# A decoder kernel with its engines' orders in a table: batched mLSTM scores, sums of experts in PSUM

## The chip, the cores and the metric

The kernel runs on all 8 cores of one Trainium2 chip, each with its own share of the batch and no exchange between them. A core has TensorE (PE, matmuls into PSUM; PEld is its loading of stationary operands), VectorE (DVE), ScalarE (ACT), GpSimd (POOL) and SyncE (SP), each with a queue of its own that is worked off strictly in order; they meet through semaphores. The metric is the device time of the slowest core in microseconds.

## The reference, cut to what matters

A core has 16 rows of 64 tokens with 128 features in float32, that is 8 tiles of 128 tokens.

```python
x = x + _L0_attn_ref(_layernorm(x), ...)              # linear attention, 16 heads of 8, rope, relu
x = x + _L0_xattn_ref(_layernorm(x), ctx, ctx, ...)   # mLSTM cell, 8 heads of 16
x = x + _L0_ffn_ref(_layernorm(x), ...)               # 8 gated experts, top 2, and two shared ones
x = x + _L1_attn_ref(_layernorm(x), ...)              # causal softmax attention, 16 heads of 8
x = x + _L1_xattn_ref(_layernorm(x), ctx, ctx, ...)   # softmax attention over the context
x = x + _L1_ffn_ref(_layernorm(x), ...)               # 20 linear experts, top 2
return x

# mLSTM: decays and scores of one row
log_D = log_fg_mat + ig[:, None, :]
D_mat = jnp.exp(log_D - max_log_D)
qk = jnp.einsum('hsd,htd->hst', qh, kh) / np.sqrt(DH)
C = qk * D_mat
normalizer = jnp.maximum(jnp.abs(C.sum(axis=-1, keepdims=True)), jnp.exp(-max_log_D))

# linear experts: one of 20
y = y + g_e[:, None] * (xf @ We_e + be_e)
```

## The kernel before, in words

A core's 8 tiles of 128 tokens are worked on in N = 4 groups of TG = 2 tiles; a tile holds two rows of 64 tokens, so a group has NB = 4 rows. Seven stages follow one another and overlap: `linear_attention` (la), `mlstm` (ml), `router` r0, `silu_experts` (se), `softmax_attentions` (at, first four groups causal, then four over the context), `router` r1 and `linear_experts` (le). Every stage gives each engine a function of a tick t; the main program runs through the ticks and in each through the stages, and so writes every engine's queue. Which step of which group is due in a tick comes from constants (a group every so many ticks, each step at a lag), and from `start`, the first tick of every stage.

In `mlstm` a row r of the batch has its own tick: `pe` issues two matmuls on zeros (IDLE = 2), the scores of four head pairs at L530, the exponent of the decay at L531 and L532 in the same bank; ScalarE takes the exponential (L474), VectorE the product (L607), and TensorE the values (L546). Four PSUM banks rotate over the rows. The gates' scans (L640 to L660) lie on 8 partitions with 256 columns, GpSimd masks queries (L459) and makes one factor of the exponent (L449).

`g.idle.work` (L57 to L62) issues such matmuls on a tile of zeros; their result is never read. They stand ahead of many steps, among them ahead of each half pair's transposes in attention. Half a pair is four of the eight score tiles of 128 tokens: scores (L1197) into two banks, maximum and difference on VectorE (L1311, L1315), exponential on ScalarE (L1135), four transposes (L1178), a copy (L1140) and eight matmuls with the values (L1249).

In `linear_experts` a tile has five matmuls of 512 columns (L1413, four experts each). Three of the results are multiplied with the gates by VectorE (L1469), two by ScalarE (L1401, 128 columns at a time), GpSimd adds the five products (L1436 to L1450), VectorE folds the 512 columns to 128 (L1484, L1486), adds the bias matmul (L1491) and x (L1493). For the last two tiles VectorE takes part of GpSimd's sums. SyncE stores a group when its x is done.

The steps of the prediction touch `Idle.work`, `mlstm` (`pe`, `act`, `pool`, `dve`), `softmax_attentions.pe` and its base (L1337), and all of `linear_experts`.

## Time and profile before

| | us |
|---|---|
| median of 3 runs | 327.43 (325.15 to 328.0) |
| the profiled execution | 321.96 |
| its span, slowest core | 319.2 (cores 316.1 to 319.2) |
| TensorE busy, matmul records | 288.9 |
| VectorE busy | 228.3 |
| ScalarE busy | 166.0 |
| GpSimd busy | 104.9 |

The profile is of one execution, on its slowest core, core 4. Busy time of TensorE is the union of matmul records, each of which holds its own latency too, so that what a matmul occupies is better read from the starts of those behind it. A float32 matmul leaves two records, so a count of x16 is eight matmuls; a transpose leaves one. In a group, the last column is the engine's idle time ahead of the group and what ended it.

### The profile page before, as it was taken

What the parts mean: (1) busy time and instruction counts of PE and PEld (TensorE: products, weight loads), DVE (VectorE), ACT (ScalarE), POOL (GpSimd) and SP (SyncE); (2) the same over time, 40 slices, a digit from 0 to 9 for tenths busy, and PEclk for the clock granted to TensorE, in tenths of its full rate; (3) what the DMA queues carried; (4) which work ended last, traced back from release to release, by engine and by line L of the source; (5) the groups of instructions that cost most, each with busy time, mean ns of one, the idle gap of its engine ahead of it and who ended that gap; (6) DMA issues with size and microseconds to landing.
All of it is one profiled execution on the core that took longest, in us unless ns stands there. A gap on an engine that the chain in (4) does not pass through costs nothing.

```text
span 319.2 us, 5975 instructions; the slowest of 8 cores (316.1 to 319.2 us)
## 1 busy us (share of the span) xinstructions
PE 288.9 (90%) x2045; PEld 179.1 (56%) x2045; DVE 228.3 (72%) x644; ACT 166.0 (52%) x418; POOL 104.9 (33%) x148
## 2 busy tenths in 40 slices
PE   8697899999869899998988999999999999989691
PEld 3364445656647688774555667766756454434230
DVE  2577646794898756868779576487587359899966
ACT  3347546443276533323474675889757373638150
POOL 7444256734032000224404120222100073757460
PEclk9999999999979999999999999999998799999967
DMA  7995000000000000000000000000000000000000
GB/s 183 275 361 203 1 3 0 2 0 1 2 0 0 4 0 0 2 0 1 2 0 2 2 1 2 3 0 2 3 2 2 0 3 0 0 16 1 16 2 33
DMA packets 2290, 9.02 MB, mean 28 GB/s; under 512 B 260, under 2 KB 1284, under 8 KB 1836
## 3 DMA queue, kind: packets, MB, share of 16 engines
q1 hardware_dynamic: 1972, 7.98, 7.7%
q10 hardware_dynamic: 288, 0.66, 0.9%
q8 instruction: 16, 0.26, 0.4%
q14 instruction: 14, 0.11, 0.1%
HBM read 8.12 MB, written 0.52 MB: 27 GB/s over the span
## 4 chain that ended last, share of the span: by engine, by line
PE 56%; DVE 25%; DMA 6%; issue 6%; ACT 5%; SPq 1%; DVEq 0%; ACTq 0%
PE psum L62 8%; PE psum L918 7%; PE psum L1413 7%; DMA pack_late<-in_late 6%; PE psum L1249 4%; PE psum L1197 3%; PE psum L948 3%; PE psum L531 3%; PE psum L546 3%; PE psum L1178 2%; DVE at_nm L1311 2%; PE psum L530 2%; DVE le_prod L1469 2%; DVE r_pre L807 2%; DVE at_prob L1315 2%
## 5 line engine op out<-in xcount | busy, mean ns | idle before, releaser
L62 PE MATMUL psum<-idle_zeros 128*128 128x512 bf16 x185 | 55.8, 401 | 9.6 <-DVE se_rest L978 2.5
L1413 PE MATMUL psum<-pack_last,r_xT 128*128 128x512 f32 x80 | 42.8, 671 | 3.3 <-DVE le_prod L1469 3.0
L918 PE MATMUL psum<-r_xT,pack_late 128*128 128x256 f32 x128 | 33.3, 384 | 0.9 <-DVE se_hid L969 0.9
L62 PEld LDWEIGHTS psum<-idle_zeros 128*128 128x128 bf16 x185 | 17.2, 102 | 28.2 <-issue 7.3
L1413 PEld LDWEIGHTS psum<-pack_last,r_xT 128*128 128x128 f32 x80 | 15.6, 211 | 19.0 <-issue 13.7
L918 PEld LDWEIGHTS psum<-r_xT,pack_late 128*128 128x128 f32 x128 | 23.6, 193 | 4.2 <-DVE se_hid L969 1.3
L1135 ACT ACTIVATE at_prob<-at_prob 128x512 f32<-128x512 f32 x32 | 20.0, 626 | 8.9 <-DVE at_prob L1315 8.6
L1401 ACT ACTIVATE le_prod<-psum,r_rw 128x128 f32<-128x128 f32 x64 | 17.9, 368 | 13.0 <-DVE r_rw L799 9.5
L1436 POOL TENSOR_TENSOR le_acc<-le_prod 128x512 f32<-128x512 f32 x8 | 10.1, 1266 | 42.7 <-ACT le_prod L1401 27.1
L1140 ACT ACTIVATE at_pT<-psum 128x512 f32<-128x512 f32 x32 | 19.0, 593 | 8.8 <-PE psum L1178 8.6
L1469 DVE TENSOR_TENSOR le_prod<-psum,r_rw 128x512 f32<-128x512 f32 x24 | 16.2, 687 | 10.1 <-PE psum L1413 9.5
L1249 PEld LDWEIGHTS psum<-at_vB,at_pT 128*64 128x64 f32 x512 | 17.9, 140 | 9.8 <-issue 8.8
L1311 DVE TENSOR_REDUCE at_nm<-psum 128x8 f32<-128x512 f32 x32 | 21.7, 678 | 2.2 <-PE psum L1197 2.2
L1315 DVE TENSOR_TENSOR at_prob<-psum,at_nm 128x512 f32<-128x512 f32 x32 | 22.1, 691 | 1.1
L75 ACT ACT_TABLE_LOAD x17 | 21.8, 1283 | 1.9 <-POOL ln_eps L1634 1.6
L1197 PE MATMUL psum<-at_km,at_ra 32*64 32x256 f32 x256 | 21.1, 399 | 0.3 <-DVE at_prob L1315 0.3
L1249 PE MATMUL psum<-at_vB,at_pT 128*64 128x18 f32 x512 | 21.1, 216 | 0.0
L899 ACT ACTIVATE se_act_g<-psum 128x256 f32<-128x256 f32 x32 | 12.1, 381 | 16.1 <-PE psum L918 11.1
L1089 POOL TENSOR_TENSOR at_km<-at_ra,pack_late 128x256 f32<-128x256 f32 x16 | 9.7, 627 | 31.2 <-ACT at_ra L1129 30.8
L1178 PE MATMUL psum<-pack_first,at_prob 128*128 128x128 f32 x128 | 19.7, 277 | 0.0
L948 PE MATMUL psum<-se_hw,pack_late 128*128 128x256 f32 x64 | 19.1, 380 | 0.0
L975 DVE TENSOR_TENSOR se_hw<-psum,se_hid 128x256 f32<-128x256 f32 x32 | 13.5, 420 | 7.2 <-PE psum L948 6.8
(225 smaller groups left out, 588.1 us busy)
## 6 DMA issues: line engine op xcount, KB each, us to landing
pack_late<-in_late SPq DMA_DIRECT2D x1, 2924.0 KB, 20.5
pack_last<-in_last SPq DMA_DIRECT2D x1, 1400.5 KB, 23.9
ctx_rows<-in_ctx_rows SPq DMA_DIRECT2D x1, 1024.0 KB, 11.8
x<-in_x SPq DMA_DIRECT2D x4, 128.0 KB, 6.2
ctx_tokens<-in_ctx SPq DMA_DIRECT2D x1, 512.0 KB, 21.5
out<-x SPq DMA_DIRECT2D x4, 128.0 KB, 1.7
pack_mid<-in_mid SPq DMA_DIRECT2D x1, 431.0 KB, 7.5
pack_early<-in_early ACTq DMA_DIRECT2D x1, 392.0 KB, 6.7
```

The costliest lines, as they stand in the source:

```text
L62: pe.matmul(bank.ap, self.zeros[:, :], self.zeros[:, :].unsqueeze(1).to_broadcast([P, 4, P]), start=True, stop=True)
L75: act.preload_act_table_set(name)
L918: mm = pe.matmul(bank.ap[:, TOK * half:TOK * half + TOK], w1[:, half, unit, :], xT[:, TOK * k:TOK * k + TOK], start=True, stop=True)
L948: mm = pe.matmul(out_ps, w2[:, unit, :], hw[:, n % 2, :], start=(unit == 0), stop=(unit == UNITS - 1))
L1135: act.activation(p, p, ACT.Exp, scale=SCALE).then_inc(exp_done, 1)
L1178: mm = pe.transpose(pT_b.ap[:, P * c:P * c + P], prob[:, k % 2, gr, P * pr:P * pr + P], g.ident[:, :])
L1197: mm = pe.matmul(s_b[gr].ap[SEQ * i:SEQ * i + SEQ, 0:W], ra[f, u, 0, SEQ * b:SEQ * b + SEQ], km[f, u, b, :, :], start=not causal(j), stop= ...
L1249: mm = pe.matmul(o_ps[q, k % PPG, 2 * VW * n:2 * VW * n + 2 * VW], pT[:, k % 2, half, P * c + SEQ * i:P * c + SEQ * i + SEQ], vB[:, j % VB ...
L1311: dve.tensor_reduce(nm[:, k % 2, gs, :], scores(half), AX.X, ALU.max).then_inc(nm_done, 1)
L1315: dve.tensor_tensor(prob[:, k % 2, gs, :].rearrange("p g (m k) -> p g m k", m=M), scores(half), nm[:, k % 2, gs, :].unsqueeze(3).to_broadc ...
L1413: pe.matmul(bank.ap, xT[:, P * n:P * n + P], we[:, c, :], start=True, stop=True).then_inc(e_ready, 1)
L1469: dve.tensor_tensor(prod[:, n % 2, c, :].rearrange("p (e d) -> p e d", e=C), e_b(n, c).ap.rearrange("p (e d) -> p e d", e=C), rw[:, n, C * ...
```

## The change

Every engine's order is now given by a table, `STEPS`: for each stage, engine and step the ticks at which its instances are issued, all stages on one count of ticks; `due` picks those of a tick. The stages and what they compute are the same. The numbers of zeros are in the table too: 45 in all where there were 185, and 3 where there were 100 behind the mLSTM's last values. The stages' insides change as well:

- mLSTM: all four rows of a group are one step. Scores are 16 matmuls of 32 x 128 by 64 columns on row tiles; the exponent comes from three accumulating sets of four; one exponential of 128 x 1024 and one product of 128 x 1024 follow. The four banks are claimed for the whole group and left by the one product. Gates are 32 matmuls of 64 columns on column tiles, and all scans have 128 partitions and 64 columns. GpSimd masks keys in two products and makes both factors in one each; queries are not masked, and `argL` and `argR` (480 KB) are not loaded.
- Attention: scores, softmax and transposes stay in halves of a pair, that is of four tiles; values are issued once for a pair, 16 matmuls, behind both halves' copies. The base x * (1 + r) - mean * r moves from VectorE to ScalarE.
- Linear experts: VectorE multiplies 128 columns of a result and adds them to an accumulator in one instruction (96, where there were 24 products of 512 columns and the folds); ScalarE's 64 products are summed by 64 matmuls with the identity into the bank that holds the bias; one addition of 128 x 256 ends a group. GpSimd has no part. VectorE's results rotate over four banks, ScalarE's over two.

```diff
+STEPS = {
+    "la": {
+        "pe": {
+            "project": (1, 3, 7, 15),
...
+            "scores": (25, 34, 43, 50),
+            "values": (32, 35, 40, 42, 46, 47, 53, 55),
+            "floor_turn": (27, 36, 44, 51),
...
+        "at_turn": (0, 0, 0, 0, 0, 0, 0, 0, 0, 0, 0, 0, 0, 0, 0, 0, 0, 0, 0, 0, 0, 0, 1, 1, 0, 0, 0, 0, 0, 0, 0, 0),
+        "at_scores": (0, 0, 0, 0, 0, 0, 0, 0),
...
+def due(ticks, t):
+
+    return [n for n, at in enumerate(ticks) if at == t]
...
-        for r in only(t, ROWS):
-            j, u, b, bank = r // NB, r // NB % 2, r % NB, row_b[r % BANKS]
-            if r == 0:
-                g.idle.work(pe, bank, 8)
-            if b == 0:
-                pe.wait_ge(qG_done, HP * j + HP)
-                pe.wait_ge(kE_done, 2 * j + 2)
-                pe.wait_ge(argL_done, 2 * j + 2)
-                pe.wait_ge(argR_done, HP * j + HP)
-            g.idle.work(pe, bank, IDLE)
-            pe.matmul(s_ps[r % BANKS], kE[:, u, b, :, :], qG[:, u, :, SEQ * b:SEQ * b + SEQ], start=True, stop=True)
-            pe.matmul(e_ps[r % BANKS], argL[:, u, b, :, :], argR[:, u, b, :, :], start=True, stop=False)
-            pe.matmul(e_ps[r % BANKS], g.ident16[:, :], causal[:, :].unsqueeze(1).to_broadcast([P, HP, SEQ]),
-                      start=False, stop=True).then_inc(scores_ready, 1)
-            bank.left = (c_done, r + 1)
-        for r in only(t - VALUES, ROWS):
...
+        for j in due(on_pe["scores"], t):
+            u = j % 2
+            g.idle.work(pe, row_b[0], ZEROS["ml_scores"][j])
+            pe.wait_ge(kE_done, 2 * j + 2)
+            pe.wait_ge(qT_done, j + 1)
+            for b in range(NB):
+                row_b[b].claim(pe)
+            for b in range(NB):
+                for hp in range(HP):
+                    f = slice(2 * HD * hp, 2 * HD * hp + 2 * HD)
+                    pe.matmul(s_ps[hp][:, SEQ * b:SEQ * b + SEQ], kE[f, u, b, :, :], qT[f, u, SEQ * b:SEQ * b + SEQ],
+                              start=True, stop=True, tile_position=(2 * HD * hp, 0), skip_group_check=True)
+            for b in range(NB):
+                pe.matmul(e_ps[b], g.ident16[:, :], causal[:, :].unsqueeze(1).to_broadcast([P, HP, SEQ]),
+                          start=True, stop=False, skip_group_check=True)
+            pe.wait_ge(argL_done, j + 1)
+            for b in range(NB):
+                r = slice(GW * b, GW * b + GW)
+                pe.matmul(e_ps[b], argL[r, u, :, :], ones_hp[r, :, :], start=False, stop=False,
+                          tile_position=(GW * b, 0), skip_group_check=True)
+            pe.wait_ge(argR_done, j + 1)
+            for b in range(NB):
+                r = slice(GW * b, GW * b + GW)
+                mm = pe.matmul(e_ps[b], ones_h2[r, :, :], argR[r, u, :, :], start=False, stop=True,
+                               tile_position=(GW * b, 0), skip_group_check=True)
+            mm.then_inc(scores_ready, 1)
+            for b in range(NB):
+                row_b[b].left = (c_done, j + 1)
+        for n in due(on_pe["values"], t):
...
+            g.idle.work(pe, out_b[k], ZEROS["ml_values"][n])
+            pe.wait_ge(c_done, j + 1)
+            if k == 0:
                 pe.wait_ge(vB_done, 2 * j + 2)
-            if r % BPT == 0:
-                out_b[n % 2].claim(pe)
+            out_b[k].claim(pe)
             for hp in range(HP):
-                mm = pe.matmul(out_ps[n % 2][q, 2 * VW * hp:2 * VW * hp + 2 * VW], cT[:, r % BANKS, hp, :],
-                               vB[:, u, b, hp, :, :], start=True, stop=True)
+                for i in range(BPT):
+                    b = BPT * k + i
...
+            act.activation(dE[:, :, :, :].rearrange("p b h s -> p b (h s)"), e_all, ACT.Exp).then_inc(exps_done, 1)
...
+            dve.tensor_tensor(cT[:, :, :, :], s_all, dE[:, :, :, :].rearrange("p b h s -> p h b s"), ALU.mult).then_inc(c_done, 1)
...
-            g.idle.work(pe, pT_b, 1)
+        for k, half in halves(on_pe["turn"], t):
...
-        for k, half in halves(t, VALUES):
+        for k in due(on_pe["values"], t):
             j = k // PPG
-            pe.wait_ge(pT_done, 2 * k + half + 1)
-            if k % PPG == 0 and half == 0:
+            pe.wait_ge(pT_done, 2 * k + 2)
+            if k % PPG == 0:
                 pe.wait_ge(vB_done, j + 1)
...
+            for n in range(HB):
+                half, c = n // (HB // 2), n % (HB // 2)
...
-            mm.then_inc(pv_done, 1)
+            mm.then_inc(pv_done, 2)
...
+        for j in due(on_act["base"], t):
+            if causal(j):
+                act.wait_ge(r_step, 2 * j + 2)
+                act.wait_ge(an_done, TG * j + TG)
+                for k in range(TG):
+                    m = TG * j + k
+                    act.activation(g.x[:, m, :], g.x[:, m, :], ACT.Identity, bias=base[:, 1, k:k + 1],
+                                   scale=base[:, 0, k:k + 1]).then_inc(base_done, 1)
...
-    BY_ACT, BY_DVE = (1, 3), (0, 2, 4)
-    N = g.tiles
-    EARLY = 3
...
+        for n in due(on_pe["sums"], t):
+            j, i = n // NA, n % NA
+            for q in range(TG):
+                pe.wait_ge(act_prod, n * TG + q + 1)
+                for e in range(C):
+                    mm = pe.matmul(y_ps[:, q, :], g.ident[:, :], prod[:, j % 2, q, i, D * e:D * e + D],
+                                   start=False, stop=(i == NA - 1 and e == C - 1), skip_group_check=True)
+            if i == NA - 1:
+                mm.then_inc(y_ready, 1)
+                y_b.left = (x_new, j + 1)
...
-            pool.tensor_tensor(sum_, p[:, 0, :], p[:, 1, :], ALU.add).then_inc(acc_done, 4 if n == LAST else 1)
-            if n == LAST:
-                continue
-            pool.wait_ge(acc_done, n * 4 + 1)
-            pool.wait_ge(dve_prod, n * 3 + 2)
-            pool.tensor_tensor(sum_, sum_, p[:, 2, :], ALU.add).then_inc(acc_done, 1)
...
-                dve.tensor_tensor(prod[:, n % 2, c, :].rearrange("p (e d) -> p e d", e=C),
-                                  e_b(n, c).ap.rearrange("p (e d) -> p e d", e=C),
-                                  rw[:, n, C * c:C * c + C].unsqueeze(2).to_broadcast([P, C, D]), ALU.mult).then_inc(dve_prod, 1)
...
+            for e in range(C):
+                for q in range(TG):
+                    if e == 0:
+                        dve.wait_ge(dve_ready, n * TG + q + 1)
+                    if i or e:
+                        dve.wait_ge(acc_step, steps_before(j, i) + TG * e + q + 1 - TG)
+                    dve.scalar_tensor_tensor(out=acc[:, j % 2, q, :], in0=by_dve(j, i, q).ap[:, D * e:D * e + D],
+                                             scalar=rw[:, TG * j + q, C * c + e:C * c + e + 1],
+                                             in1=acc[:, j % 2, q, :] if i or e else g.x[:, TG * j + q, :],
+                                             op0=ALU.mult, op1=ALU.add).then_inc(acc_step, 1)
+        for j in due(on_dve["add"], t):
+            dve.wait_ge(acc_step, steps_before(j + 1, 0))
+            dve.wait_ge(y_ready, j + 1)
...
+            dve.tensor_tensor(g.x[:, TG * j:TG * j + TG, :], y_ps, acc[:, j % 2, :, :], ALU.add).then_inc(x_new, 1)
```

TensorE in the mLSTM, before: the first group's rows, from the zeros ahead of its first row (`kE` and `qG` are masked keys and queries, `argL` and `argR` the two factors of the decay's exponent, `ml_causal` the causal mask).

```order
L62 MATMUL psum<-idle_zeros 128x512 x10
L530 MATMUL psum<-ml_qG,ml_kE 128x256
L531 MATMUL psum<-ml_argR,ml_argL 128x256
L532 MATMUL psum<-ml_causal,ident 128x256
L565 MATMUL psum<-ml_qT,pack_mid 40x256
L566 MATMUL psum<-ml_kT,ml_wgc 40x256
L580 MATMUL psum<-pack_first,ctx_rows 128x64 x4
L62 MATMUL psum<-idle_zeros 128x512 x2
L530 MATMUL psum<-ml_qG,ml_kE 128x256
L531 MATMUL psum<-ml_argR,ml_argL 128x256
L532 MATMUL psum<-ml_causal,ident 128x256
L62 MATMUL psum<-idle_zeros 128x512 x2
```

The same place after the change, the first group's scores and what follows them.

```order
L725 MATMUL psum<-ml_qT,ml_kE 128x64 x16
L728 MATMUL psum<-ml_causal,ident 128x256 x4
L733 MATMUL psum<-pack_mid,ml_argL 128x256 x4
L738 MATMUL psum<-ml_argR,pack_mid 128x256 x4
L482 MATMUL psum<-la_kvm,la_qT 64x144 x4
L765 MATMUL psum<-pack_first,ml_floor 64x8 x4
L789 MATMUL psum<-pack_first,ml_q_tok 128x128 x2
L283 MATMUL psum<-idle_zeros 128x512 x2
L490 MATMUL psum<-pack_first,la_at 128x128 x2
```

What stood as four rows of the batch, each behind two zeros, is one block of 28 matmuls on tiles of the array; the group's `exp` and product follow on ScalarE and VectorE for all four rows at once.

TensorE in attention, in groups whose keys come from the context, before: transposes of `at_prob`, scores from `at_km` and `at_ra`, values from `at_vB` and `at_pT`.

```order
L1249 MATMUL psum<-at_vB,at_pT 64x18 x8
L62 MATMUL psum<-idle_zeros 128x512
L1178 MATMUL psum<-pack_first,at_prob 128x128 x4
L1197 MATMUL psum<-at_km,at_ra 64x256 x4
L1221 MATMUL psum<-pack_late,at_acT 128x128 x2
L1229 MATMUL psum<-at_acT,pack_late 128x256
L1230 MATMUL psum<-at_acT,pack_late 128x256
L1249 MATMUL psum<-at_vB,at_pT 64x18 x8
L62 MATMUL psum<-idle_zeros 128x512
L1178 MATMUL psum<-pack_first,at_prob 128x128 x4
L1197 MATMUL psum<-at_km,at_ra 64x256 x4
```

After the change, in the same stage.

```order
L1372 MATMUL psum<-pack_first,at_prob 128x128 x4
L1461 MATMUL psum<-pack_late,at_atT 128x128 x2
L1393 MATMUL psum<-at_km,at_ra 64x256 x8
L1372 MATMUL psum<-pack_first,at_prob 128x128 x4
L1425 MATMUL psum<-at_acT,pack_late 128x256
L1426 MATMUL psum<-at_acT,pack_late 128x256
L1372 MATMUL psum<-pack_first,at_prob 128x128 x4
L1417 MATMUL psum<-pack_late,at_acT 128x128 x2
L1445 MATMUL psum<-at_vB,at_pT 64x18 x16
L1393 MATMUL psum<-at_km,at_ra 64x256 x4
L1372 MATMUL psum<-pack_first,at_prob 128x128 x4
```

The zero ahead of each half pair's transposes is gone, and values stand as 16 matmuls of a pair where they were 8 of a half.

VectorE in the linear experts, before: all of one tile of 128 tokens (`le_prod` products from PSUM with the gates, `le_acc` GpSimd's sum, `le_part` its folds).

```order
L1469 TENSOR_TENSOR le_prod<-psum,r_rw 128x512 x2
L1484 TENSOR_TENSOR le_part<-le_acc 128x256
L1486 TENSOR_TENSOR le_part<-le_part 128x128
L1469 TENSOR_TENSOR le_prod<-psum,r_rw 128x512
L1491 TENSOR_TENSOR le_part<-psum,le_part 128x128
L1493 TENSOR_TENSOR x<-x,le_part 128x128
L1458 TENSOR_TENSOR le_prod<-le_prod 128x512
L1469 TENSOR_TENSOR le_prod<-psum,r_rw 128x512 x2
```

After the change, the last group of two tiles; and TensorE's rows of the same group, where `le_prod` is now an operand.

```order
L1640 SCALAR_TENSOR_TENSOR le_acc<-psum,r_rw,x 128x128 x2
L1640 SCALAR_TENSOR_TENSOR le_acc<-psum,r_rw,le_acc 128x128 x6
L1647 TENSOR_TENSOR x<-psum,le_acc 128x256
L1640 SCALAR_TENSOR_TENSOR le_acc<-psum,r_rw,le_acc 128x128 x16
L1647 TENSOR_TENSOR x<-psum,le_acc 128x256
```

```order
L1609 MATMUL psum<-pack_first,r_rw 20x128 x2
L1603 MATMUL psum<-pack_last,r_xT 128x512 x12
L1615 MATMUL psum<-pack_last,le_rwT 128x128 x2
L1621 MATMUL psum<-le_prod,pack_first 128x128 x16
L1603 MATMUL psum<-pack_last,r_xT 128x512 x2
L1609 MATMUL psum<-pack_first,r_rw 20x128 x2
L1603 MATMUL psum<-pack_last,r_xT 128x512 x2
L1615 MATMUL psum<-pack_last,le_rwT 128x128 x2
L1621 MATMUL psum<-le_prod,pack_first 128x128 x16
```

Products, folds and the sum on GpSimd have become fused products-and-sums of 128 columns on VectorE, and matmuls with the identity on TensorE.

## Rows read from the trace of the kernel before

**Rows 1.** The page's busy time by engine, and the costliest group of TensorE.
```profile
PE 288.9 (90%) x2045; PEld 179.1 (56%) x2045; DVE 228.3 (72%) x644; ACT 166.0 (52%) x418; POOL 104.9 (33%) x148
...
L62 PE MATMUL psum<-idle_zeros 128*128 128x512 bf16 x185 | 55.8, 401 | 9.6 <-DVE se_rest L978 2.5 <-ACT la_atT L283 2.2 <-ACT la_vo L307 1.6
```

**Rows 2.** Busy time by stretch: start:end length, then engines in order, TensorE's granted clock.
```profile
42.00:89.60 47.60, 45.73 (x292) 27.57 (x291) 33.90 (x117) 20.68 (x61) 21.45 (x36) 1.00 0.01 1
89.60:184.90 95.30, 88.56 (x593) 63.50 (x594) 70.70 (x217) 45.69 (x103) 19.80 (x32) 0.98 0.00 1
184.90:241.00 56.10, 53.72 (x676) 37.27 (x674) 37.61 (x86) 42.27 (x102) 7.83 (x13) 1.00 0.01 2
241.00:273.70 32.70, 31.53 (x197) 17.23 (x198) 23.35 (x68) 18.65 (x49) 11.41 (x10) 0.90 0.01 1
273.70:319.20 45.50, 34.62 (x98) 14.75 (x97) 38.08 (x87) 18.02 (x54) 24.64 (x19) 0.89 0.04 12
```

**Rows 3.** The mLSTM: first and last of 16 rows in the chain, and values' matmuls.
```profile
42.04 0.63 PE psum L531 x2
...
81.37 0.63 PE psum L531 x2
...
49.63 0.65 PE L546 MATMUL psum<-ml_vB,ml_cT 128*64 128x34 f32 x8
```

**Rows 4.** Groups by shape: exponentials, copies, products, scans, with the mean ns of one.
```profile
L1140 ACT ACTIVATE at_pT<-psum 128x512 f32<-128x512 f32 x32 | 19.0, 593 | 8.8 <-PE psum L1178 8.6
...
L1469 DVE TENSOR_TENSOR le_prod<-psum,r_rw 128x512 f32<-128x512 f32 x24 | 16.2, 687 | 10.1 <-PE psum L1413 9.5
...
L449 POOL TENSOR_TENSOR ml_argR<-ml_cm,pack_mid 8x256 f32<-8x256 f32 x16 | 10.1, 654 | 20.2 <-DVE ml_cm L656 20.2
...
L607 DVE TENSOR_TENSOR ml_cT<-psum,ml_dE 128x256 f32<-128x256 f32 x16 | 6.6, 412 | 6.0 <-ACT ml_dE L474 6.0
...
L474 ACT ACTIVATE ml_dE<-psum 128x256 f32<-128x256 f32 x16 | 6.1, 383 | 15.2 <-PE psum L532 15.1
...
L647 DVE TENSOR_TENSOR_SCAN ml_cs<-pack_mid,ml_f_min 8x256 f32<-8x256 f32 x4 | 2.7, 678 | 0.1
```

**Rows 5.** TensorE's timeline in attention: start us, length us, engine, line, what, count of records.
```profile
215.87 0.38 PE L62 MATMUL psum<-idle_zeros 128*128 128x512 bf16 x1
216.08 0.60 PE L1178 MATMUL psum<-pack_first,at_prob 128*128 128x128 f32 x4
216.61 0.66 PE L1197 MATMUL psum<-at_km,at_ra 32*64 32x256 f32 x8
217.20 0.65 PE L1249 MATMUL psum<-at_vB,at_pT 128*64 128x18 f32 x16
218.22 0.39 PE L62 MATMUL psum<-idle_zeros 128*128 128x512 bf16 x1 [0.37 <-ACT at_pT L1140]
```

**Rows 6.** TensorE's timeline at the end: a projection, expert matmuls warm, and after a wait.
```profile
272.56 0.71 PE L1265 MATMUL psum<-pack_late,at_atT 128*128 128x128 f32 x4
273.11 2.74 PE L1413 MATMUL psum<-pack_last,r_xT 128*128 128x512 f32 x6
275.69 0.38 PE L1419 MATMUL psum<-pack_first,r_rw 128*20 128x128 f32 x2
...
303.50 5.49 PE L1413 MATMUL psum<-pack_last,r_xT 128*128 128x512 f32 x6 [2.78 <-DVE le_prod L1469]
```

**Rows 7.** VectorE's and GpSimd's timelines at the end: one comparison twice, and a sum.
```profile
284.83 0.20 DVE L806 TENSOR_TENSOR r_eq<-r_rest,r_top 128x40 f32<-128x40 f32 x1
...
294.19 1.30 DVE L806 TENSOR_TENSOR r_eq<-r_lg,r_top 128x40 f32<-128x40 f32 x1
...
294.17 1.26 POOL L1436 TENSOR_TENSOR le_acc<-le_prod 128x512 f32<-128x512 f32 x1
```

**Rows 8.** Groups by shape nearest to the new fused step of VectorE.
```profile
L1279 DVE SCALAR_TENSOR_TENSOR at_ra<-psum,pack_late 128x256 f32<-128x256 f32 x8 | 3.5, 480 | 7.8 <-PE psum L1230 7.8
...
L1491 DVE TENSOR_TENSOR le_part<-psum,le_part 128x128 f32<-128x128 f32 x8 | 2.3, 283 | 0.1
```

941 lines of the change are left out of this document (524 added, 417 removed).

## Prediction

> **What bounds the kernel now.** I read the page first, then the groups by shape, then busy time by stretch, then the timeline of single stretches. TensorE is busy for 288.9 of 319.2 us [rows 1]: the reader is to see one engine at 90% and ask what fills it. The largest group by shape is 185 matmuls on a tile of zeros, 55.8 us of records [rows 1]; they compute nothing. By stretch [rows 2]: from 42.0 to 89.6 us runs the mLSTM, TensorE busy 45.73 of 47.60; then experts and attention, 88.56 of 95.30 and 53.72 of 56.10; last the linear experts, where after 273.7 us TensorE is busy 34.62 of 45.50 and VectorE 38.08. So TensorE's queue sets the time up to 273.7 us and VectorE the last 45.5. In the mLSTM one row of the batch costs 2.62 us (15 intervals from 42.04 to 81.37 [rows 3]), so 10.5 us a group of four, and two zeros stand ahead of each row. In attention each half pair has one zero of 0.21 us (215.87 to 216.08) ahead of transposes 0.53 us, scores 0.59 and values 0.58 [rows 5].
>
> The profiled execution took 321.96 us, 2.8 more than its span; the median of the runs, 327.43, is 1.7% above it. The sum is made on the span and then scaled by 1.017.
>
> **First part: start to the end of the mLSTM, 89.6 us now.** Preparing a group: six VectorE instructions over 8 partitions x 256 elements (a scan is 678 ns [rows 4]) become 128 x 64. No row has that shape; each saves between nothing and about 0.5 us, I take 0.33, so 2.0. GpSimd's four products (654 ns each [rows 4]) become two that I take as no longer: 1.3. ScalarE's three shorter steps: 0.5. First scores at 42.0 - 3.8 = 38.2 us.
>
> The scores of a group are now one step. 16 matmuls of 64 columns: eight on tiles of the array take 0.65 with their latency [rows 5], and so do four without such tiles [rows 3]; less the 0.07 by which a record here reaches past the next start (216.61 + 0.66 against 217.20) that is 0.073 and 0.145 each, and I take the upper, 2.3 us. The two sets of four with 256 columns on four row tiles have the form of one half's scores, 0.59 a set [rows 5]. Four causal ones of bf16, each half a zero: 0.4. Together 3.9 us. One exponential over 1024 elements: 383 ns at 256 and 593 at 512 [rows 4] give 1.0. One product: 412 and 687 [rows 4] give 1.25. That product frees all four banks, so the next scores wait for it: a loop of 3.9 + 1.0 + 1.25 + 0.35 of hand-overs = 6.5 us. Behind the waiting scores on TensorE are 32 gate matmuls and 16 of values a group, 3.5 us at 0.073 or 7 at 0.145, and 0.9 of turns. They use tiles as attention's values do, so I take the lower: 3.9 + 4.4 = 8.3, with a hand-over 8.5 us a group, between 6.5 (all of it inside the waits) and 11.8. Then 38.2 + 3 x 8.5 + 9.3 (scores, exponential, product, values 1.2, closing VectorE steps 2.0) = 73.0 us, bounds 67 and 87. Of 85 zeros up to here 42 stay. The gain is 16.6 us.
>
> **Second part: the 229.6 us behind it.** TensorE is busy for 88.56 + 53.72 + 31.53 + 34.62 = 208.4 us, 91% [rows 2]. 100 zeros are issued here now and 3 after the change: 97 x 0.21 = 20.4 us less. Added are 64 matmuls 128x128 that sum ScalarE's products: two of this shape take 0.55 us (272.56 to 273.11 [rows 6]), and a quarter of a 512 one would be 0.215; I take 0.25, 16.0 us. The rest of TensorE's work stays: values of a pair come as 16 matmuls at once, no fewer. That makes 208.4 - 20.4 + 16.0 = 204.0 us. How much of the time can it be busy? Now 91% over all, 96% in the evenest stretch (53.72 of 56.10), 76% at the end [rows 2]. After the change attention's preparation stands among the experts' matmuls, and VectorE no longer binds the end (below); I take 95.5%: 213.6 us, bounds 224.6 (91%) and 208.2 (98%).
>
> The end in detail, as there the bound changes. Behind attention's last projection the order leaves 34 of the 40 expert matmuls, 25 now. Three take 2.58 us from start to start (273.11 to 275.69 [rows 6]), 0.86 each: 29.2; sums 16.0; some 20 small matmuls at about 0.25: 5. TensorE needs 50 us. VectorE has 88 fused products-and-sums left. Such an instruction isn't in the trace; a plain sum from PSUM of this size is 283 ns, the fused form on twice the elements 480 [rows 8]; I take 300: 26.4 us, with some 55 shorter ones at about 0.2 [rows 7] 38. So TensorE binds, until a fused step passes (50 - 12)/88 = 0.43 us. This piece gets 4 to 5 us longer, paid for by nine expert matmuls that leave attention.
>
> GpSimd has nothing at the end any more. Its sums show in VectorE's rows: a comparison on 40 elements, 0.20 us at 284.83, takes 1.30 at 294.19, beside a sum of GpSimd from 294.17 for 1.26 [rows 7]. I count some 10 us of such stretching after 273.7. It frees VectorE, not the engine that will bind, so it stands at nothing in the sum. The Trainium skill (SBUF — State Buffer, Terms) says that VectorE and GpSimd lock one pair of ports for a whole instruction and the loser "fully blocks"; by that rule the trace agrees. ScalarE takes eight scalings of x from VectorE inside attention, where it is busy 42.27 of 56.10 [rows 2], and two loads by DMA (480 KB) are gone; both at nothing, covered by TensorE's queue, and a few us at ScalarE if TensorE stopped binding.
>
> **Sum.** 73.0 + 213.6 = 286.6 us of span, 289.4 with the 2.8, x 1.017 = 294 us. Low ends: 67 + 204 = 271, so 278, and 276 with the sums at 0.215. High ends: 87 + 224.6 = 312, so 320.
>
> **Rivals.** (1) The zeros stood in waits. Then taking them out leaves idle time: 73 to 83, and the second part stays at 229.6, for the 16 us of sums fill what was idle at the end (10.9 us) and push the rest out by 5, less 5 of VectorE's stretching: 303 to 313 of span, 311 to 321 us. For it: at 218.22 a zero waited 0.37 us for ScalarE [rows 5]. Against it: the one at 215.87 has no wait, and its transposes start as it ends.
>
> (2) Changes of tile form cost. The new mLSTM changes form about eight times a group. If each exposes the latency that a zero's record shows beyond its spacing (0.38 against 0.21 [rows 5]), that is 4 x 8 x 0.17 = 5.4 us: 299.5 us. Against it: attention mixes the same forms, and its rows follow without a gap [rows 5]. The Trainium skill (TensorEngine Tiling (Array Packing), Key Properties) says that changing the tiling mode drains the engine; by that rule this rival would hold in full.
>
> (3) Slower: the clock. With the zeros gone TensorE streams fewer columns. After 2.78 us of waiting three expert matmuls took 5.49 us at 303.50 where 2.74 is usual at 273.11 [rows 6]: that is 1.2 GHz, and the granted clock is 0.90 and 0.89 over the last two stretches [rows 2]. Each us of work at 1.2 GHz costs up to one more. 33 us of span are gained, so it decides once 33 of the 204 us (16%) run at 1.2 GHz; the work of 184.9 to 241 alone would be 54 us more, some 345 us. Against it: that stretch has few waits, and the zeros there, some 20 of 0.21, fill only 8% of it.
>
> (4) The fixed order lets some engine wait everywhere for something late: a share of 88% and no gain in the mLSTM's loop, 232 + 87 = 319 of span, 327 us, no change.
>
> (5) More: the mLSTM loops at 6.5 us and TensorE never waits behind it: 276 to 279 us.
>
> **Chances.** The forecast with (2) in it, 280 to 308 us: 0.58. (1) in part or whole, 308 to 321: 0.22. (3): 0.08. (4): 0.05. (5): 0.07. The range 276 to 316 leaves out (3), (4) and the upper part of (1). About 1% is what a measurement of this kernel can tell from no change. Faster than that 0.87, within it 0.05, slower 0.08.
>
> **What would show it.** In the changed kernel's profile: the first exponential of 128x1024 near 42 us and the fourth some 25 us later; the mLSTM's last statistics near 73; TensorE busy 94% or more behind that; 48 to 52 us after attention's last add, with TensorE and not VectorE waited for, GpSimd idle, no comparison over 0.3 us. A fused step over 0.43 us, long waits of TensorE for ScalarE in attention, or a granted clock under 0.9 in the middle would make it wrong.

## The result and the profile after

The changed kernel takes 267.9 us (median of 4 runs, 265.33 to 268.24); the kernel before, on the same chip, 327.7. The ratio is 0.8194 (95% interval 0.8094 to 0.8293). Faster was forecast, but 294.0 us in a range of 276 to 316: the kernel is below the range. The profiled execution took 267.84 us with a span of 266.0 (its other cores 258.4 to 265.2). Medians here are over all executions of a kernel, ratios only over those in which the four cores of one die aren't all slower, at a lower clock, than the other four.

The page of the changed kernel: busy time by engine, then TensorE and its granted clock in 40 slices (beside [rows 1]).

```profile
PE 249.2 (94%) x2297; PEld 172.1 (65%) x2297; DVE 198.9 (75%) x664; ACT 159.4 (60%) x400; POOL 57.7 (22%) x106
...
PE   7569899989999999999999999999999999999996
...
PEclk9869999999999999999999858999999999999999
```

Busy time by stretch of the changed kernel, cut at the end of the mLSTM's last statistics (68.7) and of attention's last add (213.4), to be held against [rows 2]:

```profile
0.00:34.00 34.00, 26.46 (x175) 15.06 (x176) 19.40 (x61) 14.20 (x37) 17.70 (x40) 0.90 0.74 225
34.00:68.70 34.70, 32.27 (x541) 22.63 (x537) 29.72 (x121) 17.41 (x51) 12.92 (x22) 1.00 0.01 3
68.70:164.00 95.30, 92.63 (x725) 69.23 (x723) 73.73 (x234) 59.46 (x136) 20.68 (x34) 0.95 0.00 1
164.00:213.40 49.40, 47.81 (x638) 34.41 (x634) 41.41 (x114) 43.09 (x105) 6.35 (x10) 1.00 0.01 2
213.40:266.00 52.60, 50.01 (x233) 30.73 (x232) 34.61 (x140) 25.25 (x75) 0.00 (x0) 1.00 0.03 11
```

Behind the mLSTM TensorE is busy 190.5 of 197.3 us (the last three rows), where it was 208.4 of 229.6. The time sank at both ends of that ratio: 18 us less busy time, and 6.8 us idle where there were 21.2. The last stretch has no GpSimd, and TensorE, not VectorE, fills it at the full clock.

The mLSTM: ScalarE's first exponential of 1024 columns, and TensorE's scores of the first group ahead of it, by timeline.

```profile
36.59 1.02 ACT L683 ACTIVATE ml_dE<-psum 128x1024 f32<-128x1024 f32 x1 [1.55 <-PE psum L738]
...
61.63 1.02 ACT L683 ACTIVATE ml_dE<-psum 128x1024 f32<-128x1024 f32 x1
```
```profile
33.78 1.12 PE L725 MATMUL psum<-ml_qT,ml_kE 32*128 32x64 f32 x32
34.83 0.61 PE L728 MATMUL psum<-ml_causal,ident 128*128 128x256 bf16 x4
35.37 0.71 PE L733 MATMUL psum<-pack_mid,ml_argL 32*128 32x256 f32 x8
35.91 0.61 PE L738 MATMUL psum<-ml_argR,pack_mid 32*128 32x256 f32 x8
36.45 0.71 PE L482 MATMUL psum<-la_kvm,la_qT 128*64 128x144 f32 x8
```

Three group intervals take 25.04 us, 8.35 on average (7.11, 8.79 and 9.14). A group's scores take 2.67 us from 33.78 to 36.45.

The costliest new groups by shape:

```profile
L1640 DVE SCALAR_TENSOR_TENSOR le_acc<-psum,r_rw,le_acc 128x128 f32<-128x128 f32 x88 | 24.3, 343 | 4.5 <-PE psum L1603 4.4
...
L1621 PE MATMUL psum<-le_prod,pack_first 128*128 128x128 f32 x128 | 15.5, 278 | 0.0
...
L824 DVE TENSOR_TENSOR ml_cT<-psum,ml_dE 128x1024 f32<-128x1024 f32 x4 | 4.8, 1209 | 0.0
```

### The profile page after: what moved, and what is told of

Same layout as the page of the kernel before. It is cut to its first block, busy times and chain, and to the rows that moved or that the text cites. A ratio compares the mean times of both kernels' runs of the same rounds, so it can differ in the third digit from the quotient of the medians.

```text
span 266.0 us, 6399 instructions; the slowest of 8 cores (258.4 to 266.0 us)
## 1 busy us (share of the span) xinstructions
PE 249.2 (94%) x2297; PEld 172.1 (65%) x2297; DVE 198.9 (75%) x664; ACT 159.4 (60%) x400; POOL 57.7 (22%) x106
## 4 chain that ended last, share of the span: by engine, by line
PE 64%; DVE 15%; ACT 11%; issue 5%; DMA 3%; POOL 1%; DVEq 0%; SPq 0%; ACTq 0%; POOLq 0%
PE psum L1603 12%; PE psum L1120 6%; PE psum L1621 6%; PE psum L1372 5%; PE psum L1393 4%; PE psum L1150 4%; PE psum L434 3%; DMA x<-in_x 3%; PE psum L1445 3%; ACT L296 2%; ACT at_vB L1299 2%; ACT at_prob L1321 2%; PE psum L1461 1%; ACT at_pT L1326 1%; PE psum L725 1%
## 5 line engine op out<-in xcount | busy, mean ns | idle before, releaser
L1603 PE MATMUL psum<-pack_last,r_xT 128*128 128x512 f32 x80 | 36.4, 595 | 0.0
L1120 PE MATMUL psum<-r_xT,pack_late 128*128 128x256 f32 x128 | 31.8, 382 | 0.1
L1640 DVE SCALAR_TENSOR_TENSOR le_acc<-psum,r_rw,le_acc 128x128 f32<-128x128 f32 x88 | 24.3, 343 | 4.5 <-PE psum L1603 4.4
L1603 PEld LDWEIGHTS psum<-pack_last,r_xT 128*128 128x128 f32 x80 | 14.3, 190 | 14.8 <-issue 12.8
L1372 PE MATMUL psum<-pack_first,at_prob 128*128 128x128 f32 x128 | 21.1, 289 | 1.0 <-ACT at_pT L1326 0.9
L1101 ACT ACTIVATE se_act_g<-psum 128x256 f32<-128x256 f32 x32 | 11.9, 379 | 13.5 <-PE psum L1120 9.2
L1372 PEld LDWEIGHTS psum<-pack_first,at_prob 128*128 128x128 f32 x128 | 14.7, 146 | 7.3 <-issue 5.6
L1393 PE MATMUL psum<-at_km,at_ra 32*64 32x256 f32 x256 | 19.0, 415 | 0.2 <-issue 0.2
L1445 PE MATMUL psum<-at_vB,at_pT 128*64 128x18 f32 x512 | 18.1, 216 | 0.0
L1621 PE MATMUL psum<-le_prod,pack_first 128*128 128x128 f32 x128 | 15.5, 278 | 0.0
L1621 PEld LDWEIGHTS psum<-le_prod,pack_first 128*128 128x128 f32 x128 | 14.7, 192 | 1.0 <-issue 0.5
## 6 DMA issues: line engine op xcount, KB each, us to landing
ctx_rows<-in_ctx_rows SPq DMA_DIRECT2D x1, 1024.0 KB, 10.9
```

The source lines that it names most:

```text
L1120: mm = pe.matmul(bank.ap[:, TOK * half:TOK * half + TOK], w1[:, half, unit, :], xT[:, TOK * k:TOK * k + TOK], start=True, stop=True)
L1372: mm = pe.transpose(pT_b.ap[:, P * c:P * c + P], prob[:, k % 2, gr, P * pr:P * pr + P], g.ident[:, :])
L1393: mm = pe.matmul(s_b[gr].ap[SEQ * i:SEQ * i + SEQ, 0:W], ra[f, u, 0, SEQ * b:SEQ * b + SEQ], km[f, u, b, :, :], start=not causal(j), stop= ...
L1445: mm = pe.matmul(o_ps[q, k % PPG, 2 * VW * n:2 * VW * n + 2 * VW], pT[:, k % 2, half, P * c + SEQ * i:P * c + SEQ * i + SEQ], vB[:, j % VB ...
L1603: pe.matmul(bank.ap, xT[:, P * m:P * m + P], we[:, c, :], start=True, stop=True).then_inc(ready, 1)
L1621: mm = pe.matmul(y_ps[:, q, :], g.ident[:, :], prod[:, j % 2, q, i, D * e:D * e + D], start=False, stop=(i == NA - 1 and e == C - 1), skip ...
```

## The experiments

Each kernel is compared with the kernel before on its own chip (its median is 324 to 328 us), so ratios are what to compare. The changed kernel once more, `a_again`, is the measure for the others made from it.

> The changed kernel unchanged, as the measure for the three beside it and for the earlier runs with their own chip: 266 to 269 us if its first measurement holds.

265.9 us, ratio 0.8195 (0.8154 to 0.8236).

### One part of the change at a time, put into the kernel before

**Zeros out** (`b_nozeros`): the eight calls of `g.idle.work` in the router, both experts and attention are gone.

```diff
         for k, half in halves(t, TURN):
-            g.idle.work(pe, pT_b, 1)
+            pass
```

> The kernel before with only the 100 zeros behind the mLSTM left out (85 stay). Theory of the path: TensorE's queue sets the time and each zero costs its spacing of 0.21 us, so 21 us less, about 306 us. Rival, zeros in waits: most of that comes back as idle time of TensorE, 318 to 327 us. Rival, clock: with fewer columns the granted clock falls in attention, and the time is no better than before, 328 us or more.

343.1 us, ratio 1.053 (1.046 to 1.060): slower. This is the rival of the clock. The 5% come from single cores: in each of six executions at least one takes 339 us or more, at a mean clock of 0.85 or less, and in the kernel before that happened in one of 13. On the six shorter cores of the profiled execution (317 to 321 us) nothing was gained or lost. On one of them, core 4 with 318.6 us, the stretches of [rows 2] read:

```profile
89.60:184.90 95.30, 84.63 (x559) 62.60 (x559) 72.19 (x222) 47.07 (x106) 20.02 (x33) 0.93 0.00 1
184.90:241.00 56.10, 51.73 (x640) 35.85 (x639) 36.24 (x83) 41.25 (x102) 7.73 (x12) 0.92 0.01 2
241.00:273.70 32.70, 30.84 (x186) 17.12 (x185) 22.79 (x66) 17.63 (x47) 10.88 (x9) 0.82 0.00 1
273.70:318.60 44.90, 31.90 (x84) 13.62 (x82) 36.84 (x87) 18.68 (x54) 25.24 (x20) 0.87 0.04 13
```

The 21.3 us of zeros have come back entirely. A stretch loses at most its length times what the clock lacks of 1.00: 22.9 us here against 10.2 in [rows 2], so 12.7 more. TensorE's idle time is 229.0 - 199.1 = 29.9 us against 21.2, 8.7 more. Together 21.4, and the span is what it was. On core 0, 341.4 us long, the clock was 0.55 from 185 to 241 us:

```profile
185.00:241.00 56.00, 54.82 (x419) 37.64 (x417) 25.59 (x60) 29.45 (x74) 6.69 (x11) 0.55 0.01 1
```

**The new mLSTM alone** (`b_mlstm`): the function of the changed kernel, its steps on the old lags.

```diff
+    values_at = [4 * (n // 2) + 3 + n % 2 for n in range(8)]
+    on_pe = {"scores": at(0), "values": values_at, "floor_turn": at(1), "gates": at(4), "q_turn": at(6, 5), "k_turn": at(8, 7)}
...
+    on_dve = {"weigh": at(-2), "last": at(-7), "add": at(-9), "stats": at(9, 6, 8), "norm": at(7, 5), "scans": at(2)}
```

> The kernel before with the mLSTM of the changed kernel (a group's four rows in one step, gates on 128 partitions, no argL and argR loads) issued on the old ticks of a group: values of its first two rows stand ahead of the next group's scores, of its last two behind them. Zeros stay everywhere else, the mLSTM has 14 where it had 49. Theory of the prediction: the mLSTM ends some 16 us earlier and all behind it moves along, 311 us. Rival, tile forms: each change of form costs, 5 us of that are lost, 316 us or more. Rival, order: on the old ticks the stages behind it can't use the room, 320 us or more. If zeros ahead of the first scores (16 of them) are what held them, then 305 to 308 us.

323.0 us, ratio 0.994 (0.991 to 0.997). The forecast gain of 16 us isn't there. Core 4, mLSTM stretch, then its second, third and fourth exponential (the first is at 40.81), and what TensorE waited for between (timeline):

```profile
42.00:89.60 47.60, 35.62 (x410) 23.73 (x411) 24.70 (x96) 11.07 (x36) 11.20 (x21) 0.65 0.01 2
```
```profile
49.83 1.02 ACT L480 ACTIVATE ml_dE<-psum 128x1024 f32<-128x1024 f32 x1 [3.60 <-PE psum L535]
63.89 1.02 ACT L480 ACTIVATE ml_dE<-psum 128x1024 f32<-128x1024 f32 x1 [4.32 <-PE psum L535]
79.64 1.02 ACT L480 ACTIVATE ml_dE<-psum 128x1024 f32<-128x1024 f32 x1 [4.32 <-PE psum L535]
```
```profile
70.70 1.46 PE L62 MATMUL psum<-idle_zeros 128*128 128x512 bf16 x3 [3.97 <-DVE ml_h L613]
...
74.60 1.99 PE L522 MATMUL psum<-ml_qT,ml_kE 32*128 32x64 f32 x32
```

The intervals are 9.0, 14.1 and 15.8 us here where the changed kernel's average is 8.35 with the same operations. In the order of these lags TensorE waits 3.97 us for `ml_h`, so that it may claim the bank of the values' results, while the next group's scores stand behind. The clock is 0.65 in the stretch, and the 16 score matmuls (32 records) take 1.99 us where they took 1.12. By its length of 47.6 us that clock costs up to 16.7 us, as much as the gain that is missing, so order and clock have to be told apart.

**The same with more zeros** (`b_mlstm_warm`), ahead of the scores (shown), three ahead of each step of values and 6, 2, 2, 2 ahead of the floor's:

```diff
-            g.idle.work(pe, row_b[0], 0)
+            g.idle.work(pe, row_b[0], (16, 8, 8, 8)[j])
```

> The kernel before with the new mLSTM on the old ticks, as in the first run of that edit, but with zeros in it: 16 ahead of the first scores, 8 ahead of each later group's, 3 ahead of each of 8 values' steps, 6, 2, 2, 2 ahead of the floor's. Theory, clock: in the run without them TensorE was at 1.2 GHz from 40 to 95 us behind waits, some 20 us; with them the clock stays up, most of the zeros fall in the waits, and the 16 us of the prediction come out: 306 to 312 us. Rival, tile forms or the chain of a group set the pace: the clock is up and the time stays at 320 to 325 us.

331.8 us, ratio 1.025 (1.020 to 1.030): neither theory. The first exponential comes at 46.27 us (40.81 without them), and the next two intervals are 9.3 and 15.2 us:

```profile
46.27 1.02 ACT L480 ACTIVATE ml_dE<-psum 128x1024 f32<-128x1024 f32 x1 [5.65 <-PE psum L535]
55.58 1.02 ACT L480 ACTIVATE ml_dE<-psum 128x1024 f32<-128x1024 f32 x1 [3.89 <-PE psum L535]
70.82 1.03 ACT L480 ACTIVATE ml_dE<-psum 128x1024 f32<-128x1024 f32 x1 [4.74 <-PE psum L535]
```

From 46 to 90 us the clock is 0.84 here where it is 0.62 in `b_mlstm`, and waits of up to 4.0 us for `ml_h` are still there. So the clock alone isn't what holds the new mLSTM in the old order. The waits do, and the zeros ahead of the scores, which stand behind those waits and not in them, add to them. What the new mLSTM would take there at the full clock throughout, no run shows.

**The closing steps two ticks earlier** (`b_mlstm_lag`), VectorE's (shown) and with them the last roots on ScalarE and the last powers on GpSimd:

```diff
-    on_dve = {"weigh": at(-2), "last": at(-7), "add": at(-9), ...
+    on_dve = {"weigh": at(-2), "last": at(-5), "add": at(-7), ...
```

> The kernel before with the new mLSTM, and with its closing steps (denominators, h, its statistics and roots, x) two ticks earlier than in b_mlstm. There a group takes 14 to 16 us, TensorE waits 4 us in each for h, which VectorE makes behind the scans and the product of other groups. Theory, order: the operations are fast enough and only the order holds them; with this one lag changed a group takes 11 us or less, the mLSTM ends 8 to 12 us earlier and the time falls to 310 to 316 us. Rival, the operations: a group of the new kind needs its 14 us, whatever the lag, 320 us or more.

321.1 us, ratio 0.990 (0.987 to 0.993). The second and third interval are 12.5 us each, and the mLSTM's last statistics on core 4 end at 86.4 instead of 91.5. The theory of the order holds in its direction and not in its size: 12.5 and not 11. By its time alone, 320 us or more, the rival was right. The clock is still 0.69 from 40 to 90 us.

**The new linear experts alone** (`b_experts`), in the old order of tiles:

```diff
-                dve.tensor_tensor(prod[:, n % 2, c, :]..., rw[:, n, C * c:C * c + C]..., ALU.mult).then_inc(dve_prod, 1)
+                    dve.scalar_tensor_tensor(out=acc[:, n % 4, :], in0=e_b(n, c).ap[:, D * e:D * e + D],
...
+                    mm = pe.matmul(b_b.ap[:, 0:D], g.ident[:, :], prod[:, n % 4, i, D * e:D * e + D],
```

> The kernel before with the linear experts of the changed kernel only: fused products and sums on VectorE, ScalarE's products summed by 64 matmuls with the identity, GpSimd idle, in the old order of tiles. Theory of the prediction: the last piece becomes TensorE's, 25 expert matmuls x 0.86 and 16 us of sums and 5 of small ones, 42.5 us where 45.5 are taken, so 3 us less, 325 us. Rival, clock and waits: with VectorE never late TensorE also keeps its granted clock (0.90 before), 8 us less, 320 us. Rival, the sums cost: the old work was as long hidden, 5 us more, 333 us.

328.9 us, ratio 1.011 (1.005 to 1.018). The last stretch of core 2, first of this kernel (which ends at 321.9), then of the kernel before (317.7):

```profile
273.70:320.00 46.30, 44.55 (x210) 26.80 (x208) 30.09 (x105) 17.33 (x52) 0.00 (x0) 1.00 0.03 10
```
```profile
273.70:316.00 42.30, 33.14 (x94) 14.25 (x92) 37.02 (x84) 16.78 (x51) 22.93 (x18) 0.90 0.03 10
```

The third statement is nearest, and the mechanism of the second is there as well: TensorE's records grow by 11 us, its idle time falls from 9 us to 2, and the clock returns from 0.90 to 1.00. What stays is 4 us more.

**Values once a pair alone** (`b_values_pair`):

```diff
-        for k, half in halves(t, VALUES):
+        for k in (k for k, half in halves(t, VALUES) if half == 1):
             j = k // PPG
-            pe.wait_ge(pT_done, 2 * k + half + 1)
+            pe.wait_ge(pT_done, 2 * k + 2)
```

> The kernel before with only attention's values issued once a pair, 16 matmuls behind both halves' copies, everything else as it was. The prediction counted this at nothing: 325 us. What values by half cost in the changed kernel's order (2 us of matmuls, 2 us of waits, the rest clock) says 2 to 4 us less here, 321 to 323 us. Rival: 32 narrow matmuls closer together lower the clock here, 326 to 330 us.

322.2 us, ratio 0.996 (0.993 to 1.000): 1.3 us less, between 0.2 and 2.3, so at or under the low end of what was expected. Summed behind the mLSTM as in the table further down, the values' matmuls take 17.0 us where they took 19.1, and TensorE's waits 19.0 where they were 16.9: the operation is cheaper, and the old order takes that back as waits.

**All three large edits together** (`b_all3`), and with values once a pair and all zeros kept (`b_ops_warm`); the edits are those above.

> The kernel before with all three edits of the other runs (zeros behind the mLSTM out, the new mLSTM, the new linear experts), still in the old order of ticks. If the three add up as the prediction's steps do (21 + 16 + 3) it takes 287 us, and what is left to the changed kernel's 268 is the order of the table and the values once a pair. If the old order keeps nothing back it takes about 270 us and the table gives nothing. If zeros only stood in waits and the gains overlap, 300 us or more.

> The kernel before with every operation of the change in the old order of ticks, zeros kept: new mLSTM with its zeros, values once a pair, new linear experts. If operations add up (16 and 3 less, sums 4 more) 308 to 312 us; what is then left to the changed kernel, some 44 us, is its order of work and the zeros that the order makes superfluous. Rival, the order gives nothing: 285 us or less here. Rival, the new operations only pay in the new order: 320 us or more.

`b_all3` took 332 to 347 us in five executions, where the kernel before has a median of 325. Core 4, one of the longer ones at 344.1 us, in attention and behind it:

```profile
185.00:241.00 56.00, 53.87 (x482) 37.23 (x479) 27.24 (x63) 32.12 (x80) 7.66 (x13) 0.67 0.01 1
241.00:274.00 33.00, 33.00 (x243) 21.26 (x242) 20.06 (x56) 15.97 (x33) 1.19 (x2) 0.50 0.00 1
```

`b_ops_warm` took 334.4 us, ratio 1.034 (1.029 to 1.038). Its rival holds: the operations of the change, in the old order, are slower than the old ones with the zeros kept and slower without them. The changed kernel, with nearly the same instructions apart from the zeros, is faster than `b_ops_warm` by 0.21 of the time before, some 69 us. Not all of that is order. `b_ops_warm` issues 212 zeros and the changed kernel 45: 167 x 0.213 = 36 us of the 68 between their spans (330.1 and 262.0, means of eight cores). TensorE's waits are 20 us more (32.6 and 12.1), the clock costs up to 6 more, and some 6 are left over. `b_all3` has 58 zeros and saves their time, but pays with the clock: on its core 2, 322.4 us long, the mean clock is 0.894, so up to 34 us are lost, where core 2 of the changed kernel loses up to 3. So in the old order TensorE's waits are paid for once as waits and, by this account, once more as zeros or as clock.

### Parts taken from the changed kernel or added to it

**Its remaining zeros out** (`a_nozeros`; the 16 at the start stay):

```diff
-        if count:
-            bank.claim(pe)
+        if count < 16:
+            return
+        bank.claim(pe)
```

> The changed kernel with the 29 zeros behind the start left out (16 at the start stay). Theory: those 29 stand where TensorE waits anyway, so at most 29 x 0.21 = 6 us and probably under 1 us less, 267 us. Rival, path: 6 us less, 262 us. Rival, clock: they hold the granted clock in the mLSTM, and without them TensorE runs at 1.2 GHz there for some us, 270 to 275 us.

273.9 us, ratio 0.846 (0.842 to 0.851), 3% slower. It is the rival of the clock; core 1 in the mLSTM, where the changed kernel's clock was 1.00:

```profile
46.00:68.00 22.00, 18.59 (x224) 13.69 (x222) 15.06 (x66) 7.82 (x22) 7.98 (x13) 0.58 0.01 2
```

**One zero ahead of each turn** (`a_turnzeros`), **six zeros by place** (`a_fewzeros`), **six zeros in waits** (`a_zeros_waits`):

```diff
-        "at_turn": (0, 0, 0, 0, 0, 0, 0, 0, 0, 0, ..., 1, 1, 0, 0, 0, 0, 0, 0, 0, 0),
-        "at_scores": (0, 0, 0, 0, 0, 0, 0, 0),
-        "at_weigh": (0, 0, 0, 0, 0, 0, 0, 0),
+        "at_turn": (0, 0, 0, 0, 0, 0, 0, 0, 0, 1, ..., 1, 1, 0, 0, 0, 0, 0, 0, 1, 0),
+        "at_scores": (0, 0, 0, 2, 0, 0, 0, 0),
+        "at_weigh": (0, 0, 0, 0, 0, 0, 0, 2),
```

(the diff of `a_zeros_waits`; `a_fewzeros` has 1, 2, 1 ahead of turns 8, 9, 30 and 2 in `at_weigh`, `a_turnzeros` a 1 everywhere in `at_turn`).

> The changed kernel with one zero ahead of each of attention's 32 half pairs of transposes, as before the change (30 more). Theory of the path: TensorE is busy 97% there, so 30 x 0.213 = 6.4 us more, 274 us. Rival, clock: several cores of the changed kernel run some 9 us of attention at 1.2 GHz, which costs up to 4.5 us each; if the zeros stop that, the two cancel or it is faster, 264 to 269 us. Rival, waits: the zeros fall in waits, 268 us.

> The changed kernel with six more zeros, ahead of the work behind the places where cores fell to 1.2 GHz (three ahead of transposes near 147 us, one near 194, two near 204). Theory, clock: most cores keep the full clock there, the slowest is then at the 258 us of the one core that had no fall plus 6 x 0.21, so 260 us of span and 263 us, 1.5 to 2% faster than the kernel unchanged. Rival: the falls come a little later at another place, or the zeros are too few, 267 to 269 us.

> The changed kernel with six more zeros that stand where TensorE waits or right behind a row of values: two ahead of the fourth group's first scores (a wait of 0.41 us there), one each ahead of two steps of transposes, two ahead of the last turn (a wait of 0.30 us). Theory, clock: fewer falls than in the kernel unchanged at a smaller price than a_fewzeros, 0.81 of the kernel before, 262 to 263 us. Rival: no better than a_fewzeros or the kernel unchanged, 264 to 266 us.

`a_turnzeros`: 266.6 us, ratio 0.824 (0.820 to 0.828), no difference from the kernel unchanged; the clocks of its cores are 0.989 to 1.000, where the kernel unchanged had 0.968 to 0.999, so the zeros' price and the clock seem to cancel. `a_fewzeros`: 264.2, ratio 0.814 (0.810 to 0.818), its interval overlaps that of the kernel unchanged. `a_zeros_waits`: 262.4 us, ratio 0.808 (0.806 to 0.811), 1.4% faster than the kernel unchanged and the best of all. The cores of its profiled execution, at 265.0 us the slowest of six because of core 6:

```profile
core 0: 257.5 us, clock 1.000
core 2: 257.7 us, clock 0.999
...
core 6: 263.2 us, clock 0.974
```

**Sixteen zeros ahead of the first scores** (`a_start16`):

```diff
-        "ml_scores": (0, 0, 0, 0),
+        "ml_scores": (16, 0, 0, 0),
```

> The changed kernel with 16 zeros ahead of its first mLSTM scores, as many as stood there before the change (10) and ahead of the floor's turn (6). Theory: that place is on the path, so the first exponential of 1024 columns comes 16 x 0.21 = 3.4 us later and the time is 3 us longer, 271 us. Rival, waits ahead of it or behind it take them up: 268 to 269 us.

Median 270.4 us, ratio 0.827 (0.822 to 0.832), which is 2.5 us more than `a_again` and uncertain by about 2. Core 1's zeros run from 29.56 to 33.12 us, and its first exponential moves from 32.28 in `a_again` to 35.92:

```profile
29.56 3.63 PE L283 MATMUL psum<-idle_zeros 128*128 128x512 bf16 x16
33.12 1.12 PE L725 MATMUL psum<-ml_qT,ml_kE 32*128 32x64 f32 x32
```

Nothing took them up ahead of the scores; about 2.5 us of the 3.6 are left at the end.

**Sums twice** (`a_sums2`; the products that ScalarE makes count double in the output):

```diff
-                for e in range(C):
+                for e in (0, 0, 1, 1, 2, 2, 3, 3):
```

> The changed kernel with every one of the 64 matmuls that sum ScalarE's products issued twice, so that those products count double in the output. Theory: TensorE sets the end, each costs 0.24 us, 15 us more, 283 us. Rival: VectorE's fused steps (343 ns each, 33 of the last 51 us busy) set the end or share it; then the sums are partly hidden, 270 to 276 us.

279.7 us, ratio 0.864 (0.857 to 0.869): 0.044 of 324.7 is 14.3 us more for 64 matmuls, 0.22 each. TensorE sets the end.

**Values by half** (`a_values_half`), 16 blocks of 8 split off behind the next step:

```diff
-        for k in due(on_pe["values"], t):
+        for half in (1, 0):
+            for k in due(on_pe["values"], t - half):
...
-            pe.wait_ge(pT_done, 2 * k + 2)
+                pe.wait_ge(pT_done, 2 * k + half + 1)
```

> The changed kernel with a pair's 16 matmuls on the values issued as 8 and 8, the second half behind the next step (16 of 32 blocks come to stand apart, the others still touch a neighbour). Theory: matmuls take the same spacing, each block that stands apart exposes 0.07 us, about 1 us more, 269 us. Rival, clock: two pairs in a row are 32 matmuls of 18 columns, and behind such a row the clock falls; if breaking rows up stops that, 264 to 267 us. Rival, wait: half a pair's copy is waited for earlier and nothing else is due, 270 us or more.

277.6 us, ratio 0.853 (0.847 to 0.858): 10.9 us slower. "270 us or more" was expected of the rival of waits, but waits aren't the most of it. Core 2, of `a_again` first, then of this kernel:

```profile
120.00:164.00 44.00, 42.84 (x536) 30.85 (x533) 34.59 (x79) 33.40 (x83) 9.09 (x14) 0.96 0.01 2
164.00:215.00 51.00, 49.41 (x562) 33.36 (x561) 41.28 (x127) 41.63 (x100) 6.35 (x10) 0.97 0.01 2
```
```profile
120.00:164.00 44.00, 41.88 (x459) 28.90 (x465) 30.34 (x67) 28.80 (x71) 10.46 (x17) 0.88 0.01 2
164.00:215.00 51.00, 48.37 (x617) 35.10 (x613) 39.09 (x108) 39.36 (x93) 6.34 (x10) 0.93 0.01 2
```

The clock takes up to 5.6 us more here (44 x 0.08 + 51 x 0.04). Behind the mLSTM, by the mean of eight cores from start to next start, values take 19.0 us where they took 16.9, waits 5.7 where they were 3.6, and scores and transposes 1.7 us more each. The edit also moves each block by a step in an order that is tight, so this doesn't price the form alone; in `b_values_pair` that was 2.1 us of TensorE's work and 1.3 us of time.

## Why the prediction was wrong, step by step

The forecast is 26.1 us above the result. By the terms of its sum: 5.5 us from scaling span to median, 4.3 from the first part, 16.3 from the second. Even the low end, 276, let TensorE be busy all the time behind the mLSTM (it took 204.0 there and not the 208.2 that the text names as the bound); what broke the range is that its work isn't 204.0 us.

**Scaling, 294.0 - 286.6 = 7.4 us forecast, 1.9 measured.** The changed kernel's median is its profiled execution. The factor 1.017 was a property of which execution had been profiled before.

**"First scores at 38.2 us": failed, 33.78.** The six zeros ahead of the floor's turn (37.47 to 38.87) and the ten ahead of the first row (39.09 to 41.45) stood directly ahead of the first scores, and the step priced only the operations of VectorE, GpSimd and ScalarE. `a_start16` puts 16 back: 3.6 us. The step also counted from 42.0, the start of L531, where the old scores (L530) began at 41.45. The miss is 4.4, on the core whose start was slowest (clock 0.90 up to 34 us); on the other seven cores of the same execution the first scores start between 29.41 and 32.82.

**"8.5 us a group": 8.35, near by luck in part**, for errors cancel: scores 2.67 us and not 3.9, exponential 1.02 (1.0), product 1.21 (1.25), and what stands between the end of a group's scores and the next scores takes more than forecast, 5.7 us and not 4.6. The end, 68.7 and not 73.0, is within the bounds 67 to 87 and off by the start. But the step's cause was wrong: it gave the gain to the operations. `b_mlstm` has them and gains 0.6%, `b_mlstm_lag` 1%; in the old order the gain doesn't come out.

**"TensorE's work 204.0 us": failed, 190.5; "95.5% busy": 96.5%.** This is the large miss, 13.5 us of work and 2.8 of idle. For its parts I summed each TensorE timeline behind the mLSTM from start to next start, less waits, and took the mean of eight cores, before and after:

| term behind the mLSTM | forecast | measured |
|---|---|---|
| zeros | -20.4 | 23.4 to 0.8: -22.6 |
| 64 sums | +16.0 | +14.9 |
| 40 expert matmuls | 0 | 39.3 to 36.1: -3.2 |
| attention's scores and values | 0 | 38.2 to 34.3: -3.9 |
| waits, and the end behind the last matmul | -11.6 | 21.6 to 6.2: -15.4 |
| whole stretch | -16.0 | 227.1 to 196.0: -31.1 |

The step "the rest of TensorE's work stays" failed, and for two reasons.

For the expert matmuls it took records at a granted clock of 0.90 and 0.89 over as they were (the 40 of them took 39.3 us, where 0.86 each is 34.4), although another step of the same prediction said that VectorE would no longer be waited for there: if the wait goes, the fall behind it goes too. `b_experts` shows that on its own, 0.90 to 1.00. Zeros in slow stretches cost more than 0.21 for the same reason.

For attention it wasn't the clock, which was 0.98 and 1.00 over attention's stretches before [rows 2]. "Values of a pair come as 16 matmuls at once, no fewer" counted matmuls, and a block of them also has a part that doesn't grow with its number. The changed kernel at the full clock:

```profile
185.99 0.60 PE L1372 MATMUL psum<-pack_first,at_prob 128*128 128x128 f32 x4
186.42 0.38 PE L1454 MATMUL psum<-pack_first,at_at 128*128 128x128 f32 x2
...
187.64 0.60 PE L1372 MATMUL psum<-pack_first,at_prob 128*128 128x128 f32 x4
188.17 0.66 PE L1393 MATMUL psum<-at_km,at_ra 32*64 32x256 f32 x8
188.76 1.11 PE L1445 MATMUL psum<-at_vB,at_pT 128*64 128x18 f32 x32
189.81 0.71 PE L1461 MATMUL psum<-pack_late,at_atT 128*128 128x128 f32 x4
```

Sixteen values take 1.05 us (188.76 to 189.81), where eight took 0.58 before (220.15 to 220.73, and [rows 5]): 2 x 0.58 - 1.05 = 0.11 less a pair, 1.8 us for 16 pairs, of 1.9 measured. Scores of two halves that come to stand together take 0.62 us (165.06 to 165.68) and two apart 2 x 0.59, about five times a core; they are 1.9 us less. The other differences are under 2 us each.

**"48 to 52 us after attention's last add, TensorE waited for": right.** 52.6 us, TensorE busy 50.01 of them. A sum costs 0.23 us (0.25). A fused step's record is 0.343 us long (0.30 was taken), but the records overlap and 88 fill 24.3 us (26.4), so VectorE is far from binding. GpSimd is idle and no comparison is over 0.2 us. `a_sums2` confirms who binds.

**Rival 1, zeros in waits.** False of the changed kernel; in `b_nozeros` 8.7 of 21 us come back as waits.

**Rival 2, changes of tile form.** There is a cost, about half of what it assumed. Four transposes take 0.43 us when the step behind them has their own form (185.99 to 186.42) and 0.53 when it has another (187.64 to 188.17). In the kernel before, L1230 takes 0.44 us ahead of a zero (215.43) and 0.52 ahead of values (224.99); two zeros take 0.43 ahead of scores of their own form (45.91) and, in the changed kernel, 0.53 ahead of values (48.38). The argument against the rival, that rows follow without a gap, doesn't hold: a record's length includes its latency, so it reaches the next start whether or not that start was put off. The Trainium skill (TensorEngine Tiling (Array Packing), Key Properties) says that a change of tiling mode drains the engine; by that rule the trace agrees, with 0.09 to 0.10 us for a change. With 0.10 for its 0.17, the rival's 32 changes come to 3 us; the batched scores were cheaper than forecast by more than that (2.67 and not 3.9, four times), so it didn't decide. It is also why 16 values at once cost less than twice 8.

**Rival 3, the clock, given 8%.** It didn't decide here, but the argument against it, that the stretch has few waits, read the zeros as spare. `b_nozeros` is this rival in full, in the kernel before: 5% slower. The changed kernel can leave most zeros out because its order has real work where TensorE waited: waits fall from 16.9 to 3.6 us behind the mLSTM, and taking the 29 zeros out that it keeps behind its start costs 3% (`a_nozeros`). The prediction named a clock under 0.9 in the middle as a sign of being wrong: the page has one slice at 0.5, from 153 to 160 us, and the stretch around it 0.95.

**Rivals 4 and 5.** The new order, taken as the thing that makes engines wait, is the part that gives. Rival 5 (276 to 279) was nearest in time: TensorE hardly waits, as it said, but the mLSTM's loop isn't 6.5 us.

**Where the 60 us come from, then.** Not from any edit by itself: zeros out +5.3%, mLSTM -0.6%, experts +1.1%, values -0.4%, the operations together +3.4%. The table is what makes the others worth something, by interleaving stages so closely that TensorE hardly waits or slows. Over the whole kernel, by means of eight cores, the span falls from 317.5 to 262.0 us: 140 zeros fewer are 30 us, waits that fall from 26.7 to 12.1 are 15, the sums cost 15, and the other 26 are the new mLSTM, the expert matmuls, attention's fixed parts, the end and the clock. The prediction charged the table with nothing but a busy share. How the gain divides inside it (which engine's order, which stage) stays open; no run takes the new order with the old operations.

## What to carry to other kernels

Work taken from a busy engine counts only if the order behind it closes the gap: test an edit with its order, and don't sum gains that were each argued as if the rest ran at the same clock. Before removing idle matmuls, look at what will stand in their place; where it is a wait, keep them, and put them into waits, which gave the last 1.4% here. When a step of an estimate removes a wait of TensorE, price the records behind that wait at the full clock. Where narrow matmuls of one tile form can stand together, let them: each change of form cost about 0.1 us here.

## What was unexpected of the hardware

Falls of the granted clock to 1.2 GHz came without a wait over 0.5 us just before. Core 6 of the changed kernel, TensorE's timeline where its longest one begins:

```profile
147.00 2.05 PE L1445 MATMUL psum<-at_vB,at_pT 128*64 128x18 f32 x64
149.46 0.39 PE L1387 MATMUL psum<-at_cm,ident 128*128 128x256 bf16 x2 [0.41 <-ACT at_km L1349]
149.78 0.66 PE L1393 MATMUL psum<-at_km,at_ra 32*64 32x256 f32 x8
150.69 0.75 PE L1372 MATMUL psum<-pack_first,at_prob 128*128 128x128 f32 x4 [0.25 <-ACT at_pT L1326]
151.23 0.63 PE L1454 MATMUL psum<-pack_first,at_at 128*128 128x128 f32 x2
151.66 0.63 PE L1403 MATMUL psum<-pack_first,at_an 128*128 128x128 f32 x2
```

Ahead of the fall TensorE did two pairs' values, 32 matmuls of 18 columns, and waited 0.41 and 0.25 us. Two transposes at 151.23 then take 0.43 us to the next start, where the same two take 0.27 at 193.81. All eight cores of this execution run the same queue. Seven of them fall here, near 195 or near 205 us, at places of the same kind; core 1 doesn't, and its span is 258.4 us beside core 6's 266.0. Six zeros at these places removed most falls (`a_zeros_waits`: seven of its eight cores at 0.999 or more). What sets a fall off stays open: on the same core two pairs' values at 134.48, with a wait of 0.32 us behind them, are followed by no fall, and `a_values_half` breaks the rows of values up and has a lower clock, not a higher one. It was a second surprise, the same matmuls in 16 blocks more, 11 us slower.
